# Two more result lanes for the experts of a routed FFN, in a tile that has become free, and two pairs of semaphores merged

## The chip, the cores and the metric

One core of one Trainium2 chip runs the kernel. The metric is the device time of one execution in microseconds: the median of 3 runs of the kernel before is 898.7 us, with 898.57 and 900.42 as the lowest and the highest.

## What is computed

Two layers over x, 8 sequences of 128 tokens with 512 features, 1,024 tokens in all. Layer 0 is a grouped cross attention with rotary positions and 32 heads and then a dequantized sparse linear layer. Layer 1 is a single-head cross attention and then a mixture of experts, which is the part that the change touches:

```python
logits = xf @ gate_w.T
w, idx = jax.lax.top_k(logits, TOP_K)          # TOP_K = 2
w = jax.nn.softmax(w, axis=-1)
combine = jnp.zeros((T, NUM_EXPERTS), dtype=x.dtype).at[jnp.arange(T)[:, None], idx].add(w)
...
    return (acc + c[:, None] * (xf @ W.T + b), None)
```

There are 32 experts with a 512x512 weight each. Every block's result is scaled by the tanh of a gate and added to x.

## The kernel before, in words

The program has two blocks. The first does layer 0's attention. The second, from line 1001 on, does the linear layer, layer 1's attention, the router and the experts. Each engine has its own list of instructions, written out by hand in the order in which it runs them; semaphores order the engines among each other.

The router ranks the tokens of each expert, and a slot holds up to 128 tokens of one expert. 32 slots are the experts' first 128 tokens each, 4 more (ALWAYS = 36) are for experts that have more; further ones run only if needed. For slot k these steps are done:

- GpSimd gathers the slot's token rows from HBM (`take`, L1119) into one of 8 lanes, eight slots ahead.
- SyncE loads the expert's weights (1 MB, L1045) into a ring of twelve buffers.
- TensorE turns the tokens (`turn`, L1716); ScalarE copies their upper part (`turned_upper`, L1217), VectorE subtracts for the lower part (`turned_rest`, L1508). The weights are split in the same way in two halves (`expert_upper`, L1227, and `expert_rest`, L1514).
- TensorE multiplies, twelve matmuls of 128x512 (`multiply`, by `product`, L129 to L131), into one of four banks of PSUM.
- ScalarE copies the bank into a result lane (`keep_result`, L1233). Before, there are four lanes, the four quarters of the tile `loaded`, which held weights earlier in the program.
- GpSimd scatters the lane to its rows in HBM (`give`, L1127). The landing increments that lane's semaphore `y_out`.

`keep_result(k)` waits for the product k and for the scatter of the result that was in the lane before. On ScalarE the order in one slot is: weights of slot k+1 (first half), tokens of k+1, weights of k+1 (second half), result k. During slots 3 to 10 a small copy for the bias (`comb_kept`, L1212) goes ahead of that. VectorE adds a bias tile (`add_bias`, L1426) in each of these slots and does steps for the slots beyond 32 (`far_slots`, `far_places`) in slots 3 to 7, 11 and 12.

On GpSimd the order is: gathers 0 to 3, the combine weights (`combine_weights`, L1098 to L1111), gathers 4 to 7, and then for each k gather k+8 and scatter k. At the end SyncE waits for the scatters of all lanes (`given`), reads the rows back, and VectorE adds them to x with their weights (L1582).

The tile `summed`, two rows of 512 per partition, holds the sums of the linear layer and after that small tables of the router (`before_raw`, `ones_raw`, `weighted`); during the experts nothing of it is used.

Of the kernel before, what the change touches and what calls it, by code (L numbers as in the profile page):

```python
# [4 lines left out]
F32 = mybir.dt.float32  # L5
# [4 lines left out]
ALU = mybir.AluOpType  # L10
ACT = mybir.ActivationFunctionType
# [5 lines left out]
T = NB * S  # L17
E = 512
KC = E // P
# [4 lines left out]
TOP = 2  # L24
# [16 lines left out]
def program(nc, a, out):  # L41

    root = ExitStack()
    with root:
# [3 lines left out]
        def sem(name):  # L48
            return root.enter_context(nc.semaphore(name))
# [101 lines left out]
        loaded = sb("loaded", [P, KC, E])  # L151
# [6 lines left out]
        with ExitStack() as phaseA:  # L158
# [692 lines left out]
        LANES = 4  # L851
# [40 lines left out]
        w_in = [sem(f"w_in{k}") for k in range(AHEAD)]  # L892
        taken = last_xn
        TAKEN = NB
        result = loaded
        xn_rows = nc.dram_tensor("xn_rows", [T, E], F32, kind="Internal").ap()
        picked = nc.dram_tensor("picked", [TOP * T, E], F32, kind="Internal").ap()
        rows_out = sem("rows_out")
# [33 lines left out]
                                    "pkept", "omm", "added"))  # L932
        r_turned, r_kept, r_logits, r_best, r_onehot, r_coded, r_rank, r_place, r_at, r_codes = (
            sem(f"r_{n}") for n in ("turned", "kept", "logits", "best", "onehot", "coded", "rank", "place", "at", "codes"))
        r_exp, r_sum, r_inv, r_wts, r_comb, r_combT, r_combk, r_bias, r_added = (
            sem(f"r_{n}") for n in ("exp", "sum", "inv", "wts", "comb", "combT", "combk", "bias", "added"))
        m_const, constants, exact, m_step, far_counted, far_built, far_at, far_laid, rows_ready, tokens_ready, owners_ready, m_out = (
            sem(n) for n in ("m_const", "constants", "exact", "m_step", "far_counted", "far_built", "far_at", "far_laid",
                             "rows_ready", "tokens_ready", "owners_ready", "m_out"))
        t_in = [sem(f"t_in{k}") for k in range(TAKEN)]  # L940
        y_out = [sem(f"y_out{k}") for k in range(LANES)]
        t_turned, t_hi, t_lo, w_hi_s, w_lo_s, e_half, e_mm, e_kept = (
            sem(n) for n in ("t_turned", "t_hi", "t_lo", "w_hi_done", "w_lo_done", "e_half", "e_mm", "e_kept"))
        y_in = [sem(f"y_in{t}") for t in TILES]
# [46 lines left out]

        def bank_of(k):
            return psum[(6, 7, 4, 2)[k % LANES]][:, :]

        def chosen_y(t):
            return ring[2 + t // 2][:, 2 * (t % 2):2 * (t % 2) + 2, :]

        def after(engine, semaphore, count):

            if count > 0:  # L1000
                engine.wait_ge(semaphore, count)
# [6 lines left out]
        with nc.Block() as block:  # L1008
            @block.sync
            def _(sp):  # L1010
                sp.dma_start(weight[:, :, :], w_parked).then_inc(f_words, 16)
                sp.dma_start(b1[:, :, :], a["b1"]).then_inc(g_bias, 16)
                sp.dma_start(bias[:, :], a["fbias"].partition_broadcast(P)).then_inc(f_small, 16)
                sp.dma_start(w_raw[1], a["wq1"]).then_inc(g_in[1], 16)
                sp.dma_start(gw[:, :, :], a["gw"]).then_inc(g_tables, 16)
                sp.dma_start(c_raw[:, :, :], a["ctx"]).then_inc(g_tables, 16)
                sp.dma_start(numbers[:, :], a["numbers"].partition_broadcast(P)).then_inc(g_tables, 16)
                sp.dma_start(pair_codes[:, :, :], a["pair_codes"]).then_inc(g_tables, 16)
                for k in (*range(EARLY), RING):
                    sp.dma_start(ring[k], a["ew"][k]).then_inc(w_in[k], 16)  # L1020
                sp.wait_ge(f_added, NB)
                sp.dma_start(before_raw[:, :], a["before"]).then_inc(m_const, 16)
                for n in range(3):
                    sp.dma_start(eb_raw[n * NX:(n + 1) * NX, :], a["eb"]).then_inc(m_const, 16)

                def keep_rows(tiles):
                    for t in tiles:
                        sp.wait_ge(ln_norm, 3 * NB + t + 1)
                        sp.dma_start(xn_rows.rearrange("(p t) e -> p t e", t=NB)[:, t, :], last_xn[:, t, :]).then_inc(rows_out, 16)

                sp.wait_ge(g_smm, 2)
                for k in (*range(EARLY, RING - 4), RING - 2, RING - 1):
                    sp.dma_start(ring[k], a["ew"][k]).then_inc(w_in[k], 16)
                keep_rows(TILES)
                sp.wait_ge(g_omm, NB)
                for k in range(RING - 4, RING - 2):
                    sp.dma_start(ring[k], a["ew"][k]).then_inc(w_in[k], 16)

                def weights(k, expert):
                    sp.wait_ge(w_lo_s, 2 * (last_user(k) + 1))  # L1040
                    if isinstance(expert, int):
                        src = a["ew"][expert]
                    else:
                        src = a["ew"][bass.ds(expert, 1)].rearrange("o p c n -> p (o c) n")
                    sp.dma_start(ring[buffer_of(k)], src).then_inc(w_in[buffer_of(k)], 16)  # L1045

                def extra_weights(k):
                    weights(k, sp.value_load(owner_at[0:1, k - NX:k - NX + 1], min_val=0, max_val=NX - 1))

                def given(slots):  # L1050

                    for lane in range(LANES):
                        sp.wait_ge(y_out[lane], 16 * len(range(lane, slots, LANES)))

                for k in range(AHEAD, NX):
                    weights(k, k)
                sp.wait_ge(owners_ready, 1)
                for k in range(NX, ALWAYS):
                    extra_weights(k)
                given(ALWAYS)  # L1060
                with if_needed(sp):
                    for k in REST:
                        extra_weights(k)
                    given(SLOTS)
                for t in TILES:
                    sp.dma_start(chosen_y(t), picked.rearrange("(c p t) e -> p c t e", c=TOP, p=P)[:, :, t, :]).then_inc(y_in[t], 16)
                for first, last in ((0, 3), (3, 6), (6, 8)):
                    sp.wait_ge(y_added2, TOP * last)
                    sp.dma_start(out[:, first:last, :], x[:, first:last, :]).then_inc(m_out, 16)
                sp.wait_ge(m_out, 16 * 3)  # L1070

            @block.gpsimd
            def _(pool):
# [20 lines left out]
                                            pair_codes[:, t, :].unsqueeze(2).broadcast_to([P, TOP, NX]), ALU.mult).then_inc(r_coded, 1)  # L1094

                def combine_weights():
                    pool.wait_ge(r_inv, 1)
                    nc.gpsimd.tensor_tensor(wts[:, :, 0], winv[:, :], gates[:, 3:4].broadcast_to([P, NB]), ALU.mult).then_inc(r_wts, 1)  # L1098
                    pool.wait_ge(r_wts, 1)
                    nc.gpsimd.tensor_tensor(wts[:, :, 1], wts[:, :, 0], ediff[:, :], ALU.mult).then_inc(r_wts, 1)  # L1100
                    pool.wait_ge(r_wts, 2)
                    nc.gpsimd.tensor_tensor(onehot_w[:, :, :, :], onehot[:, :, :, :].bitcast(F32),
                                            wts[:, :, :].unsqueeze(3).broadcast_to([P, NB, TOP, NX]), ALU.mult).then_inc(r_wts, 1)
                    pool.wait_ge(r_wts, 3)
                    nc.gpsimd.tensor_tensor(comb[:, :, :], onehot_w[:, :, 0, :], onehot_w[:, :, 1, :], ALU.add).then_inc(r_wts, 1)
                    pool.wait_ge(r_wts, 4)
                    for n in (0, 2):
                        last = nc.gpsimd.tensor_copy(comb3[:, :, n, :], comb[:, :, :])
                    last.then_inc(r_wts, 1)
                    pool.wait_ge(r_wts, 5)  # L1110
                    nc.gpsimd.tensor_tensor(comb3[:, :, 1, :], comb[:, :, :], comb3[:, :, 0, :].bitcast(F32), ALU.subtract).then_inc(r_comb, 1)  # L1111

                def take(k):

# [7 lines left out]

                def give(k):

                    lane = k % LANES
                    pool.wait_ge(e_kept, k + 1)
                    pool.indirect_dma_start(out=picked, out_offset=bass.IndirectOffsetOnAxis(ap=place_row[:, k:k + 1].bitcast(U32), axis=0),  # L1127
                                            in_=result[:, lane, :], in_offset=None, bounds_check=TOP * T - 1, oob_is_err=False).then_inc(y_out[lane], 16)

                pool.wait_ge(f_added, NB)  # L1130
                nc.gpsimd.memset(ones_raw[:, :], 1.0).then_inc(constants, 1)
# [32 lines left out]
            def _(act):  # L1164
# [62 lines left out]
                    nc.scalar.activation(expert_hi(k)[:, rows, :], ring[buffer_of(k)][:, rows, :], ACT.Copy).then_inc(w_hi_s, 1)  # L1227

                def keep_result(k):
                    lane = k % LANES  # L1230
                    act.wait_ge(e_mm, k + 1)
                    after(act, y_out[lane], 16 * (k // LANES))
                    nc.scalar.activation(result[:, lane, :], bank_of(k), ACT.Copy).then_inc(e_kept, 1)  # L1233

                def one(k, end):
                    if k + 1 < end:
# [81 lines left out]
            def _(dve):  # L1318
# [99 lines left out]
                def invert_sum():  # L1418
                    dve.wait_ge(r_exp, 1)
                    nc.vector.tensor_scalar_add(edp1[:, :], ediff[:, :], 1.0).then_inc(r_sum, 1)  # L1420
                    dve.wait_ge(r_sum, 2)
                    nc.vector.reciprocal(winv[:, :], edp1[:, :]).then_inc(r_inv, 1)

                def add_bias(t):
                    dve.wait_ge(r_bias, t + 1)
# [160 lines left out]
            def _(pe):  # L1586
# [102 lines left out]
                    mm.then_inc(r_codes, 1)  # L1689

                def turn_comb(t):
                    pe.wait_ge(r_comb, 1)
                    after(pe, r_combk, t)
                    nc.tensor.transpose(psum[5][0:3 * NX, 0:P], comb3[:, t, :, :].rearrange("p n e -> p (n e)").bitcast(F32), ident[:, :]).then_inc(r_combT, 1)

# [187 lines left out]
```

## Time and profile before

| what | value |
| --- | --- |
| median of 3 runs | 898.7 us |
| the profiled execution's own time | 898.27 us |
| its span | 896.4 us |
| TensorE matmul busy | 830.5 us (93%) |
| VectorE busy | 654.3 us (73%) |
| ScalarE busy | 396.9 us (44%) |
| GpSimd busy | 431.7 us (48%) |

The profile is of one execution; what its own time has beyond the span lies ahead of and behind the instructions that it shows. Busy shares are means over the whole span; the experts run from about 740 us on. In the time lines a row gives start, duration, engine, line, operation, what it writes and reads, its shape, how many instructions are merged in it, and in brackets the idle time of the engine before it with what ended it.

### The profile page before, as it was taken

The page shows a single profiled execution, that of the slowest core. Times are in us where ns is not written, and L with a number is a line of the kernel's source. Part 1 is how long each engine was busy: PE and PEld are TensorE (multiplying, and loading weights), DVE is VectorE, ACT ScalarE, POOL GpSimd, SP SyncE. Part 2 cuts the span into 40 slices and gives each one's busy share as a digit, 9 for nine tenths or more (in the row PEclk, how much of TensorE's full clock was granted, in tenths as well). Part 3 has the DMA queues.
Part 4 walks back from the last instruction along what each step waited for, and adds up shares of the span by engine and source line. Part 5 has one row for each costly group of instructions (what it writes and reads, how often), then busy time and mean ns, then how long its engine had stood idle before and what let it go on. Part 6 is the DMA issues. An engine that isn't in the chain of part 4 may idle for free. (4 is left out here: it accounts for less than half of the span.)

```text
span 896.4 us, 13107 instructions
## 1 busy us (share of the span) xinstructions
PE 830.5 (93%) x4337; PEld 698.0 (78%) x4337; DVE 654.3 (73%) x1285; ACT 396.9 (44%) x1010; POOL 431.7 (48%) x386
## 2 busy tenths in 40 slices
PE   5889999999999999999999999987989999899980
PEld 4778888888888888888888888766878687678860
DVE  4888788867778867778876788774372667799975
ACT  4744244334335324424434424344124536788970
POOL 5488558336347535436633633402020148777730
PEclk9999999999999999999999999999999969899995
DMA  8401102001101101101300120007100678899607
GB/s 330 167 1 64 55 1 107 12 1 48 72 1 58 59 0 47 71 1 42 122 0 0 51 90 1 1 1 289 58 12 1 264 263 285 285 307 353 230 35 283
DMA packets 25946, 91.13 MB, mean 102 GB/s; under 512 B 6577, under 2 KB 7089, under 8 KB 18849
## 3 DMA queue, kind: packets, MB, share of 16 engines
q1 hardware_dynamic: 19744, 81.00, 24.3%
q0 software_dynamic: 6144, 9.46, 3.0%
q8 instruction: 25, 0.41, 0.2%
q14 instruction: 33, 0.26, 0.1%
HBM read 86.23 MB, written 14.68 MB: 113 GB/s over the span
## 5 line engine op out<-in xcount | busy, mean ns | idle before, releaser
L370 POOL TENSOR_TENSOR qT<-straight,turned 128x512 f32<-128x512 f32 x64 | 83.1, 1300 | 141.5 <-DVE turned L594 141.3
L478 ACT ACTIVATE probs<-bank,negmax 128x128 f32<-128x128 f32 x256 | 90.7, 366 | 136.1 <-DVE negmax L605 136.1
L594 DVE TENSOR_TENSOR turned<-bank,sinT 64x512 f32<-64x512 f32 x160 | 110.2, 689 | 2.2
L129 PE MATMUL bank<-wo_hi,oT_hi 128*128 128x512 f32 x256 | 100.5, 393 | 6.2 <-DVE oT_lo L618 6.2
L129 PE MATMUL bank<-xT_hi,wq_hi 128*128 128x512 f32 x256 | 104.4, 408 | 2.0 <-DVE xT_lo L105 2.0
L131 PE MATMUL bank<-xT_hi,wq_lo 128*128 128x512 f32 x256 | 100.2, 391 | 0.0
L131 PE MATMUL bank<-wo_hi,oT_lo 128*128 128x512 f32 x256 | 99.8, 390 | 0.0
L130 PE MATMUL bank<-wo_lo,oT_hi 128*128 128x512 f32 x256 | 99.8, 390 | 0.0
L130 PE MATMUL bank<-xT_lo,wq_hi 128*128 128x512 f32 x256 | 99.6, 389 | 0.0
L485 ACT ACTIVATE pT_hi<-bank 128x512 fp32r<-128x512 f32 x64 | 38.3, 599 | 128.0 <-PE bank L763 128.0
L592 DVE TENSOR_TENSOR straight<-bank,cosT 128x512 f32<-128x512 f32 x80 | 55.3, 691 | 40.5 <-PE bank L131 36.6
L374 POOL TENSOR_TENSOR probs<-probs,invtotal 128x512 f32<-128x512 f32 x64 | 66.8, 1044 | 21.0 <-DVE invtotal L610 21.0
L1514 DVE TENSOR_TENSOR cT_lo<-ring,cT_hi 128x1024 fp32r<-128x1024 f32 x56 | 68.2, 1218 | 11.6 <-ACT cT_hi L1227 11.6
L601 DVE COPY_PREDICATED_SCALAR bank<-closed_key,masked 128x128 f32 x256 | 71.1, 346 | 0.3 <-issue 0.3
L490 ACT ACTIVATE oT_hi<-bank 128x512 fp32r<-128x512 f32 x64 | 38.7, 604 | 72.4 <-PE bank L131 72.4
L623 DVE SCALAR_TENSOR_TENSOR x<-bank,gates,x 128x512 f32<-128x512 f32 x64 | 47.9, 749 | 31.0 <-PE bank L131 30.9
L756 PE MATMUL bank<-kT,qT 128*128 128x128 f32 x512 | 68.1, 276 | 2.0 <-POOL qT L370 2.0
L756 PEld LDWEIGHTS bank<-kT,qT 128*128 128x128 f32 x512 | 62.2, 192 | 2.8 <-issue 2.0
L129 PE MATMUL bank<-cT_hi,xT_hi 128*128 128x512 f32 x144 | 60.9, 423 | 3.6 <-DVE xT_lo L1508 1.8
L618 DVE TENSOR_TENSOR oT_lo<-bank,oT_hi 128x512 fp32r<-128x512 f32 x64 | 44.3, 691 | 25.0 <-ACT oT_hi L490 23.6
L129 PEld LDWEIGHTS bank<-wo_hi,oT_hi 128*128 128x128 f32 x256 | 48.1, 188 | 17.4 <-DVE oT_lo L618 7.5
L1227 ACT ACTIVATE cT_hi<-ring 128x1024 fp32r<-128x1024 f32 x56 | 59.1, 1056 | 0.0
(229 smaller groups left out, 2079.8 us busy)
## 6 DMA issues: line engine op xcount, KB each, us to landing
ring<-in_ew SPq DMA_DIRECT2D x28, 1024.0 KB, 8.5
raw_big<-in_wq SPq DMA_DIRECT2D x8, 1024.0 KB, 4.7
raw_big<-in_wo SPq DMA_DIRECT2D x8, 1024.0 KB, 4.8
early_w<-in_ew SPq DMA_DIRECT2D x8, 1024.0 KB, 9.1
ring<-picked SPq DMA_DIRECT2D x8, 512.0 KB, 7.3
raw_k<-in_wk SPq DMA_DIRECT2D x8, 256.0 KB, 5.0
ctx_raw<-in_ctxT SPq DMA_DIRECT2D x4, 512.0 KB, 5.9
raw_v<-in_wv SPq DMA_DIRECT2D x8, 256.0 KB, 5.0
```

What stands on the lines that cost most here:

```text
L129: nc.tensor.matmul(out_, hi, r_hi, start=start, stop=False)
L130: nc.tensor.matmul(out_, hi, r_lo, start=False, stop=False)
L131: return nc.tensor.matmul(out_, lo, r_hi, start=False, stop=stop)
L370: nc.gpsimd.tensor_tensor(dst, straight[:, k, :], turned[:, k, :], ALU.add).then_inc(rope_sum, 1)
L374: nc.gpsimd.tensor_tensor(probs[:, u % 2, :, :], probs[:, u % 2, :, :], invtotal[:, u % UNITS, :].unsqueeze(2).broadcast_to([P, GR, S]), A ...
L478: ex = nc.scalar.activation(probs[:, u % 2, h, :], bank_scores[u % 2][:, h * S:(h + 1) * S], ACT.Exp, bias=negmax[:, u % UNITS, h:h + 1], ...
L592: nc.vector.tensor_tensor(straight[:, k, :], bank[:, :], cosT[:, tok], ALU.mult)
L594: last = nc.vector.tensor_tensor(turned[dst, k, :], bank[src, :], sinT[src, tok], ALU.mult)
L601: kept_ = nc.vector.copy_predicated(bank_scores[u % 2][:, h * S:(h + 1) * S], closed_key[:, u, :], masked[:, :].broadcast_to([P, S]))
L756: mm = nc.tensor.matmul(bank_scores[u % 2][:, h * S:(h + 1) * S], qT[:, u // 4, h, q], kT[:, keys], start=True, stop=True)
L1227: nc.scalar.activation(expert_hi(k)[:, rows, :], ring[buffer_of(k)][:, rows, :], ACT.Copy).then_inc(w_hi_s, 1)
L1514: nc.vector.tensor_tensor(expert_lo(k)[:, rows, :], ring[buffer_of(k)][:, rows, :], expert_hi(k)[:, rows, :].bitcast(F32), ALU.subtract).t ...
```

## The change

The result lanes become six: four are the quarters of `loaded`, as before, and two the halves of `summed` (`result_of`). Scatter and copy go by k modulo 6, each lane has its own `y_out`, and the copy of result k waits for the scatter of result k-6. The banks of PSUM stay four. Semaphore `r_inv` is replaced by the third increment of `r_sum`, and `r_comb` by the sixth of `r_wts`.

```diff
-        result = loaded
+        RESULTS = 6
...
-        y_out = [sem(f"y_out{k}") for k in range(LANES)]
+        y_out = [sem(f"y_out{k}") for k in range(RESULTS)]
...
+        def result_of(k):
+            lane = k % RESULTS
+            return loaded[:, lane, :] if lane < KC else summed[:, lane - KC, :]
...
-                    for lane in range(LANES):
-                        sp.wait_ge(y_out[lane], 16 * len(range(lane, slots, LANES)))
+                    for lane in range(RESULTS):
+                        sp.wait_ge(y_out[lane], 16 * len(range(lane, slots, RESULTS)))
...
-                    pool.wait_ge(r_inv, 1)
+                    pool.wait_ge(r_sum, 3)
...
-                    nc.gpsimd.tensor_tensor(comb3[:, :, 1, :], comb[:, :, :], comb3[:, :, 0, :].bitcast(F32), ALU.subtract).then_inc(r_comb, 1)
+                    nc.gpsimd.tensor_tensor(comb3[:, :, 1, :], comb[:, :, :], comb3[:, :, 0, :].bitcast(F32), ALU.subtract).then_inc(r_wts, 1)
...
                 def give(k):
-                    lane = k % LANES
+                    lane = k % RESULTS
                     pool.wait_ge(e_kept, k + 1)
...
-                                            in_=result[:, lane, :], in_offset=None, bounds_check=TOP * T - 1, oob_is_err=False).then_inc(y_out[lane], 16)
+                                            in_=result_of(k), in_offset=None, bounds_check=TOP * T - 1, oob_is_err=False).then_inc(y_out[lane], 16)
...
                 def keep_result(k):
-                    lane = k % LANES
+                    lane = k % RESULTS
                     act.wait_ge(e_mm, k + 1)
-                    after(act, y_out[lane], 16 * (k // LANES))
-                    nc.scalar.activation(result[:, lane, :], bank_of(k), ACT.Copy).then_inc(e_kept, 1)
+                    after(act, y_out[lane], 16 * (k // RESULTS))
+                    nc.scalar.activation(result_of(k), bank_of(k), ACT.Copy).then_inc(e_kept, 1)
...
-                    nc.vector.reciprocal(winv[:, :], edp1[:, :]).then_inc(r_inv, 1)
+                    nc.vector.reciprocal(winv[:, :], edp1[:, :]).then_inc(r_sum, 1)
...
-                    pe.wait_ge(r_comb, 1)
+                    pe.wait_ge(r_wts, 6)
```

No engine's instructions change places; what differs is what they wait for. ScalarE before, from the copy of result 4 to the copy of result 6 (the names after "waits" are the semaphores; the number behind `y_out` is the lane):

```order
L1233 ACTIVATE loaded<-bank 128x512 [waits y_out0,e_mm]
L1212 ACTIVATE combT<-bank 96x128 [waits r_combT]
L1227 ACTIVATE cT_hi<-ring_4191 128x2x512 [waits e_half,w_in6]
L1217 ACTIVATE xT_hi<-bank 128x4x128 [waits e_mm,t_turned]
L1227 ACTIVATE cT_hi<-ring_4191 128x2x512 [waits e_mm]
L1233 ACTIVATE loaded<-bank 128x512 [waits y_out1,e_mm]
L1212 ACTIVATE combT<-bank 96x128 [waits r_combT]
L1227 ACTIVATE cT_hi<-ring_4192 128x2x512 [waits e_half,w_in7]
L1217 ACTIVATE xT_hi<-bank 128x4x128 [waits e_mm,t_turned]
L1227 ACTIVATE cT_hi<-ring_4192 128x2x512 [waits e_mm]
L1233 ACTIVATE loaded<-bank 128x512 [waits y_out2,e_mm]
```

The same place in the change:

```order
L1237 ACTIVATE summed<-bank 128x512 [waits e_mm]
L1216 ACTIVATE combT<-bank 96x128 [waits r_combT]
L1231 ACTIVATE cT_hi<-ring_4191 128x2x512 [waits e_half,w_in6]
L1221 ACTIVATE xT_hi<-bank 128x4x128 [waits e_mm,t_turned]
L1231 ACTIVATE cT_hi<-ring_4191 128x2x512 [waits e_mm]
L1237 ACTIVATE summed<-bank 128x512 [waits e_mm]
L1216 ACTIVATE combT<-bank 96x128 [waits r_combT]
L1231 ACTIVATE cT_hi<-ring_4192 128x2x512 [waits e_half,w_in7]
L1221 ACTIVATE xT_hi<-bank 128x4x128 [waits e_mm,t_turned]
L1231 ACTIVATE cT_hi<-ring_4192 128x2x512 [waits e_mm]
L1237 ACTIVATE loaded<-bank 128x512 [waits y_out0,e_mm]
```

The copies of results 4 and 5 go to the new tile and wait for the product alone; lane 0 is waited for first by the copy of result 6.

## Rows read from the trace of the kernel before

**Rows 1.** Waits from 736 to 875 us: who waited for whom, total, times, longest.

```profile
ACT loaded L1233 <- PE bank L131: 17.9, 30, 3.0
ACT loaded L1233 <- DMA picked<-loaded,place_row: 4.0, 1, 4.0
PE bank L1716 <- DMA words<-xn_rows,place_token: 0.7, 1, 0.7
```

**Rows 2.** Time line of ScalarE: weights 5, result 4, weights 6, results 20 and 35.

```profile
757.95 1.05 ACT L1227 ACTIVATE cT_hi<-ring 128x1024 fp32r<-128x1024 f32 x1
762.96 0.60 ACT L1233 ACTIVATE loaded<-bank 128x512 f32<-128x512 f32 x1 [3.96 <-DMA picked<-loaded,place_row]
...
763.61 1.05 ACT L1227 ACTIVATE cT_hi<-ring 128x1024 fp32r<-128x1024 f32 x1
...
822.35 0.60 ACT L1233 ACTIVATE loaded<-bank 128x512 f32<-128x512 f32 x1 [0.21 <-PE bank L131]
...
871.34 0.60 ACT L1233 ACTIVATE loaded<-bank 128x512 f32<-128x512 f32 x1 [2.73 <-PE bank L131]
```

**Rows 3.** The chain that ended last: scatters of results 0 and 35 (start, us).

```profile
755.49 7.38 DMA picked<-loaded,place_row
...
872.71 3.18 DMA picked<-loaded,place_row
```

**Rows 4.** Stretches: length, busy us of PE, PEld, DVE, ACT, POOL, clock, DMA, GB/s.

```profile
762.00:764.00 2.00, 0.81 (x4) 0.41 (x3) 0.00 (x0) 1.04 (x3) 1.70 (x2) 1.00 0.93 350
...
768.00:770.00 2.00, 2.00 (x6) 1.59 (x5) 1.97 (x5) 1.11 (x2) 1.70 (x2) 0.50 0.80 175
...
776.00:780.00 4.00, 4.00 (x24) 3.26 (x22) 4.00 (x7) 3.65 (x6) 2.92 (x3) 1.00 0.70 234
```

**Rows 5.** Time line of TensorE: end of slot 4, first and last matmul of slot 6.

```profile
758.46 0.39 PE L130 MATMUL bank<-cT_lo,xT_hi 128*128 128x512 f32 x1
758.68 0.39 PE L131 MATMUL bank<-cT_hi,xT_lo 128*128 128x512 f32 x1
...
766.57 0.79 PE L129 MATMUL bank<-cT_hi,xT_hi 128*128 128x512 f32 x1 [1.74 <-ACT loaded L1233]
...
771.43 0.63 PE L131 MATMUL bank<-cT_hi,xT_lo 128*128 128x512 f32 x1
```

**Rows 6.** Time line of VectorE: weights of slots 6, 7 and 8, a bias addition.

```profile
764.69 1.23 DVE L1514 TENSOR_TENSOR cT_lo<-ring,cT_hi 128x1024 fp32r<-128x1024 f32 x1 [2.94 <-ACT cT_hi L1227]
...
768.46 1.22 DVE L1514 TENSOR_TENSOR cT_lo<-ring,cT_hi 128x1024 fp32r<-128x1024 f32 x1
...
772.50 0.69 DVE L1426 TENSOR_TENSOR x<-bank,x 128x512 f32<-128x512 f32 x1 [1.09 <-PE bank L1701]
...
774.30 1.23 DVE L1514 TENSOR_TENSOR cT_lo<-ring,cT_hi 128x1024 fp32r<-128x1024 f32 x1 [0.78 <-ACT cT_hi L1227]
```

**Rows 7.** Time line of GpSimd: scatters 2, 3, 12, 13, 17 and 27.

```profile
761.77 1.03 POOL L1127 DMA_INDIRECT picked<-loaded,place_row  x1 [0.30 <-issue]
...
764.44 1.01 POOL L1127 DMA_INDIRECT picked<-loaded,place_row  x1 [0.31 <-issue]
...
795.00 1.44 POOL L1127 DMA_INDIRECT picked<-loaded,place_row  x1 [0.30 <-issue]
...
799.00 1.43 POOL L1127 DMA_INDIRECT picked<-loaded,place_row  x1 [0.31 <-issue]
...
814.92 1.43 POOL L1127 DMA_INDIRECT picked<-loaded,place_row  x1 [0.31 <-issue]
...
847.64 1.30 POOL L1127 DMA_INDIRECT picked<-loaded,place_row  x1 [0.31 <-issue]
```

**Rows 8.** DMA issues: gathers from 742 to 846 us, scatter 18; median us to landing.

```profile
words<-xn_rows,place_token POOLq DMA_INDIRECT x32, 6.8
...
picked<-loaded,place_row POOLq DMA_INDIRECT x1, 9.1
```

More of the change, by code:

```diff
@@ L934, in program @@
             sem(f"r_{n}") for n in ("turned", "kept", "logits", "best", "onehot", "coded", "rank", "place", "at", "codes"))
-        r_exp, r_sum, r_inv, r_wts, r_comb, r_combT, r_combk, r_bias, r_added = (
-            sem(f"r_{n}") for n in ("exp", "sum", "inv", "wts", "comb", "combT", "combk", "bias", "added"))
+        r_exp, r_sum, r_wts, r_combT, r_combk, r_bias, r_added = (
+            sem(f"r_{n}") for n in ("exp", "sum", "wts", "combT", "combk", "bias", "added"))
         m_const, constants, exact, m_step, far_counted, far_built, far_at, far_laid, rows_ready, tokens_ready, owners_ready, m_out = (
```

## The prediction

> **What bounds the kernel now.** I read the trace in five steps, each narrower than the last: the list of waits, the time lines of ScalarE and TensorE, the table of stretches with the clock, the time line of VectorE, and at the end GpSimd's time line with the landing times. The page's shares (table above) put TensorE first, but a share says nothing about one late buffer, so I begin with the list of waits in the expert part. There ScalarE's copies of expert results wait 30 times for TensorE, 17.9 us in all, as they should, and once for a scatter that empties a result lane: 4.0 us [rows 1]. That single wait is the target of this change. Everything else in the list is either small or a wait of an engine that is not the last.
>
> ScalarE's time line shows where it is. The upper part of expert 5's weights ends at 757.95 + 1.05 = 759.00, and then the copy of result 4 starts only at 762.96, released by the scatter [rows 2]. The chain of waits agrees: the scatter of result 0 was issued at 755.49 and took 7.38 us to land, which is 762.87 [rows 3]. It is lane 0's first reuse, and it is late because GpSimd issues nine gathers and the combine weights ahead of its first scatter, while the copy of result 0 had long been done.
>
> The stall costs more than its own length. TensorE ran its last matmul of expert 4 at 758.68, had expert 5 ready, and then nothing: it was busy 0.81 of 2.00 us from 762 to 764, and after this pause the granted clock stood at 0.50 (1.2 GHz of 2.4) in 768 to 770, against 1.00 before and later [rows 4]. Expert 6's twelve matmuls, 766.57 to 771.43, follow each other at 4.86/11 = 0.44 us; at the full clock the step is 0.23 (758.68 minus 758.46) [rows 5]. So the two effects on TensorE are 3.96 us of wait and 11 x 0.21 = 2.3 us of half clock, 6.3 together.
>
> But TensorE does not set the pace here. From 776 to 780 VectorE is busy 4.00 of 4.00 us [rows 4]: with the bias additions and the bookkeeping for far slots it needs some 4 us per expert (774.30 - 768.46 less its two waits of 1.09 and 0.78 is 3.97 [rows 6]). So the gain has to be read from VectorE's idle time, not from TensorE's.
>
> **The change, part by part.** *Six lanes.* The copy of result k now waits for the scatter of result k-6, not k-4. Copies 4 and 5 wait for no scatter at all. Copy 4 starts when ScalarE is free and TensorE done, at 758.68 + 0.39 = 759.07 [rows 5], 3.9 us earlier. Queued behind it on ScalarE were expert 6's weights: before, they ended at 763.61 + 1.05 = 764.66 [rows 2]; now near 761.
>
> VectorE then: its first instruction on expert 6 started at 764.69 after 2.94 us idle, so VectorE itself was free at 761.75, later than the new 761 [rows 6]. This idle time goes whole: 2.94. Next it waited 1.09 us at 772.50 for a bias product of TensorE, which sat behind the half-clock matmuls. With the shift, expert 6's matmuls run from about 763.6 to 766.4 at full clock, and VectorE wants that product at 772.50 - 1.09 - 2.94 = 768.5: this idle time goes too. The last, 0.78 us at 774.30, was for ScalarE, which was behind the same slow expert; it goes as well [rows 6]. The sum on VectorE: 2.94 + 1.09 + 0.78 = **4.8 us**. From 774.30 on VectorE has no idle time until TensorE takes over the chain again, so this is what arrives there, and what follows is the same work shifted as a whole. Between 4.8 (VectorE) and 6.3 (TensorE) I take 4.8, because VectorE is the engine with no slack in that stretch, and keep 6.3 as the end of the range.
>
> *What is late next.* Copy 6 now waits for the scatter of result 0, which lands at 762.87 [rows 3]; TensorE finishes expert 6 at about 766.4, so there are 3.5 us of margin. Copy 8 needs the scatter of result 2, issued at 761.77; with the longest landing time of the loop, 9.1 us, that is 770.9 [rows 7, 8], and copy 8 comes two such experts of 3.97 after copy 6, near 774. GpSimd keeps a backlog, though: in the kernel before it caught up only because the loop stood still. Scatter 4 comes no sooner than 764.44 + 2.67 (a pair, below) = 767.1 [rows 7], 8.0 after copy 4 starts at 759.07; if that lag stays, 8.0 + 9.1 = 17.1 us have to fit under six experts at the later pace, 6 x (871.34 - 822.35)/15 = 19.6 us [rows 2]. They fit, with 2.5 us over. With four lanes, 13.1, they would not.
>
> The gathers could also be next: TensorE waited 0.7 us for one just before the stall [rows 1]. Gather k+8 is issued ahead of scatter k, so gather 8 went out before 755.49, and with the median landing of 6.8 us [rows 8] it is there at about 762.3; TensorE wants it near 766. Not on the path; if it were, the 0.7 of that earlier wait is the price.
>
> *Merged semaphores and the second tile.* GpSimd's first combine step waits for the third increment of a semaphore where it waited for the first of another, and TensorE's transposes for the sixth: the same instructions release them, none is added. The copy to the other tile is the same copy of 128x512. SyncE's end wait has two lanes more, but it goes through them in order and the last result is in the last lane, so the added waits are past when it gets there; behind it stands the last landing of 3.18 us as before [rows 3]. All of it together: nothing.
>
> The sum: 4.8 us off. The profiled execution took 898.27 us, 0.43 below the median of the runs; from its own time the sum gives 893.5, from the median 898.7 it gives **893.9**, which I predict for the median.
>
> **The rivals.** *GpSimd gets slower and the wait comes back later.* One pair of gather and scatter took 764.44 - 761.77 = 2.67 us while VectorE stood idle, its scatter 1.01; beside a VectorE that never rests it took 799.00 - 795.00 = 4.00, the scatter 1.44 [rows 7]. The change removes the idle time in which GpSimd was quick. At 4.00 per pair from scatter 2 on, scatter 14 is issued at 761.77 + 12 x 4.00 = 809.8 and lands, at 9.1, at 818.9; copy 20 wants its lane at 822.35 - 4.8 = 817.6 [rows 2]. A wait of 1.3 us, and if the clock falls again 2.3 more: 1.2 to 3.5 us of the gain are left, 895.2 to 897.5. Against it: from scatter 3 to scatter 12 the nine pairs took (795.00 - 764.44)/9 = 3.40 us each, waits included, less than the loop's 3.97, so GpSimd should gain on the copies first.
>
> The Trainium skill, "SBUF — State Buffer", section "Who interferes with whom", has a rule that speaks for this rival and so against the change: a VectorE instruction with two inputs in SBUF contends with a GpSimd instruction that reads SBUF, and whoever issues first keeps the port. The trace agrees that these issues stretch, from 1.01 to 1.44 us. By the rule at its fullest the time would be this rival's.
>
> *GpSimd becomes the bound: slower.* If the pair stayed at 4.00 also from scatter 14 to scatter 27, where the loop settles at 3.27 per expert, every copy would wait for its lane. Thirteen pairs x 0.73 = 9.5 us and the 1.3 from above are 10.8 lost against 4.8 gained: 6.0 slower, 904.7. The point at which it turns: a pair of 3.27 + (4.8 - 1.3)/13 = 3.54 us. Against it stands that from scatter 17 to scatter 27 GpSimd issued a pair each (847.64 - 814.92)/10 = 3.27 us [rows 7], as fast as the loop, with VectorE nearly full.
>
> *The wait was not the reason.* If something else released copy 4 at 762.96, or another late buffer holds the loop until the same moment, nothing changes: 898.7. Landing and release lie 0.09 us apart, which leaves little for it.
>
> *TensorE's share arrives whole.* If VectorE's small steps slide into its new gaps, the full 6.3 comes off: 892.4.
>
> **How the numbers follow.** What a measurement here can tell from no change is about 0.2%, 1.8 us. The forecast, 4.8 off, gets 0.74; the whole 6.3 gets 0.04; the wait that comes back later 0.12, of which four fifths still are faster by over 1.8; no effect 0.06; GpSimd as the bound 0.04. Faster: 0.74 + 0.04 + 0.10 = 0.88. Same: 0.06 + 0.02 = 0.08. Slower: 0.04. The range goes from the full 6.3 off, less the 0.4 by which the profiled execution lay under the median, 892.0, to the middle of the returning wait, 896.4.
>
> **What would show it.** Right: no wait of ScalarE for a scatter, copy 4 near 759.1, the granted clock at 1.00 through 764 to 772, VectorE without idle time from about 762 to 790, and expert 8's weights started on VectorE near 769.5. Scatters trail their copies by 5 to 9 us in the middle of the loop. Wrong: a wait for a scatter at copies 6 to 20, a second stretch at clock 0.50, or the chain of waits running through GpSimd; then the sum of 4.8 is cut by that wait and its clock.

## The result and the profile after

The changed kernel took 895.61 us as the median of 10 runs (893.46 to 898.77), the kernel before 899.82 us in 10 runs beside it (898.56 to 901.12). The ratio is 0.9961, with a 95% interval of 0.9945 to 0.9976: 3.5 us faster, between 2.2 and 5.0. Two later sets gave 0.9951 [0.9933, 0.9969] and 0.9954 [0.9936, 0.9973].

The profiled execution of the changed kernel took 898.36 us, 0.1 us more than the profiled one of before (898.27). Read as a whole it would say that nothing was won; read by stage it says something else. Its page and its waits from 735 to 885 us (who waited for whom, total, times, longest) first:

```profile
span 896.6 us, 13106 instructions
...
ACT loaded L1237 <- PE bank L131: 11.4, 23, 2.0
ACT summed L1237 <- PE bank L131: 5.6, 10, 2.7
```

ScalarE's copies of results now go to two tiles, and no copy waits for a scatter any more; the wait of 4.0 us of [rows 1] is gone. ScalarE's time line, copies of results 0, 3, 4 and 35:

```profile
748.76 0.60 ACT L1237 ACTIVATE loaded<-bank 128x512 f32<-128x512 f32 x1 [1.45 <-PE bank L131]
...
758.58 0.60 ACT L1237 ACTIVATE loaded<-bank 128x512 f32<-128x512 f32 x1
762.11 0.60 ACT L1237 ACTIVATE summed<-bank 128x512 f32<-128x512 f32 x1
...
869.99 0.60 ACT L1237 ACTIVATE summed<-bank 128x512 f32<-128x512 f32 x1 [2.73 <-PE bank L131]
```

Copy 4 comes 3.53 us after copy 3. From copy 0 to copy 35 the loop takes 869.99 - 748.76 = 121.2 us. In the kernel before, copy 0 was at 744.78 and copy 35 at 871.34 [rows 2], 126.6 us. So the loop gained **5.3 us**, but in this execution it also began 4.0 us later. 1.0 us of that was there by 681 us, about half of it from the linear layer, where the granted clock was 0.83 in the mean of 600 to 620 us, against 0.91 in the kernel before. Where the rest comes from stands in the table of stretches (length, busy us of TensorE, its weight loads, VectorE, ScalarE, GpSimd, clock, DMA, GB/s), in the router stage, ahead of the first changed lane. Before:

```profile
716.00:720.00 4.00, 2.62 (x23) 2.42 (x22) 3.44 (x17) 2.66 (x6) 2.89 (x7) 1.00 1.01 365
```

After:

```profile
716.00:720.00 4.00, 4.00 (x22) 4.00 (x20) 3.48 (x15) 2.47 (x6) 2.34 (x7) 0.50 1.02 389
```

About as many instructions ran (22 matmuls against 23), but the granted clock had already fallen to 0.50, where in the execution before it still stood at 1.00. The end of the program added another 1.5 us (26.6 from copy 35 to the end of the span, against 25.1): the last scatter took 3.71 us to land instead of 3.18 [rows 3], and the read back in the chain that ended last took 7.36 instead of 3.76.

```profile
871.36 3.71 DMA picked<-summed,place_row
...
877.23 7.36 DMA ring<-picked
```

The mean clock of single runs suggests that the early fall is not in every one: 3 of these 10 runs lie at 0.964 with 898.36 to 898.77 us, 7 at 0.970 to 0.973 with 893.46 to 895.85.

### The profile page after: what moved, and what is told of

Read it like the earlier page. It is cut to its first block and busy times, and to the rows that moved or that the text cites. A ratio compares the mean times of both kernels' runs of the same rounds, so it can differ in the third digit from the quotient of the medians.

```text
span 896.6 us, 13106 instructions
## 1 busy us (share of the span) xinstructions
PE 833.8 (93%) x4337; PEld 701.8 (78%) x4337; DVE 654.1 (73%) x1285; ACT 397.5 (44%) x1010; POOL 438.2 (49%) x386
```

## The experiments

**Four lanes: the merged semaphores alone.**

```diff
-        RESULTS = 6
+        RESULTS = 4
```

> The changed kernel with four lanes: only the merged semaphores are left of the change. Lane theory: the wait of some 4 us at the copy of result 4 is back, the time is that of before within 0.2% (0 us, at most 1 either way). Rival, that the merged semaphores bring part of the gain: 1 us or more faster than before.

Ratio 1.0000 [0.9983, 1.0016]. ScalarE's copies 3 and 4:

```profile
754.78 0.60 ACT L1237 ACTIVATE loaded<-bank 128x512 f32<-128x512 f32 x1
763.30 0.60 ACT L1237 ACTIVATE loaded<-bank 128x512 f32<-128x512 f32 x1 [4.22 <-DMA picked<-loaded,place_row]
```

The wait is back, the loop takes 126.7 us (copies 0 and 35 at 744.95 and 871.66), and the merged semaphores are worth nothing that can be measured (1.5 us either way by the interval).

**Five lanes.**

```diff
-        RESULTS = 6
+        RESULTS = 5
```

> Five lanes: copy 4 waits for no scatter, copy 5 waits for the scatter of result 0, which in the profile of before lands at 762.87, against 762.6 at which expert 5 would be done. Lane theory: the wait shrinks to under 1 us and nearly all of the gain of six lanes stays, 3.5 to 5 us faster than before. Rival, that each lane pays its share (two lanes, two halves): about 2 us faster.

Ratio 0.9980 [0.9959, 1.0002]; the loop takes 122.2 us (745.00 to 867.18), so 4.4 of the 5.3 us are there with one lane more, not half. The whole time does not show it: the ratio stands for 1.8 us, below the 3.5 to 5 expected, and its interval includes no change. What the sixth lane adds is seen in four short waits:

```profile
785.36 0.60 ACT L1237 ACTIVATE loaded<-bank 128x512 f32<-128x512 f32 x1 [0.54 <-DMA picked<-loaded,place_row]
...
807.85 0.60 ACT L1237 ACTIVATE loaded<-bank 128x512 f32<-128x512 f32 x1 [0.58 <-DMA picked<-loaded,place_row]
...
815.02 0.60 ACT L1237 ACTIVATE summed<-bank 128x512 f32<-128x512 f32 x1 [1.06 <-DMA picked<-summed,place_row]
818.23 0.60 ACT L1237 ACTIVATE loaded<-bank 128x512 f32<-128x512 f32 x1 [0.23 <-DMA picked<-loaded,place_row]
```

**Four lanes, scatter 0 earlier.** In the kernel before, on GpSimd:

```diff
-                for k in range(FIRST_TAKES, TAKEN):
+                for k in range(FIRST_TAKES, FIRST_TAKES + 2):
                     take(k)
                 for k in range(ALWAYS):
-                    if k + TAKEN < ALWAYS:
-                        take(k + TAKEN)
                     give(k)
+                    if k + FIRST_TAKES + 2 < ALWAYS:
+                        take(k + FIRST_TAKES + 2)
```

> The kernel before with four lanes, but GpSimd issues two gathers instead of five between the combine weights and the first scatter, and from then on scatter k ahead of gather k+6. Late scatter theory: scatter 0 is issued near 750.5 instead of 755.5 and lands near 758, before copy 4 wants the lane at 759.1; the wait is gone without a new lane and 3.5 to 5 us come off, as with six lanes. Rival, that four lanes are too few in themselves: waits of about a microsecond stay and under 2 us come off. Rival, that gathers six ahead come late: TensorE waits for tokens, and less than 2 us come off or it is slower.

Ratio 0.9977 [0.9961, 0.9992]. ScalarE's copies 0, 3, 4 and 35, four lanes and no wait for a scatter:

```profile
748.31 0.60 ACT L1233 ACTIVATE loaded<-bank 128x512 f32<-128x512 f32 x1 [1.44 <-PE bank L131]
...
758.19 0.60 ACT L1233 ACTIVATE loaded<-bank 128x512 f32<-128x512 f32 x1
761.72 0.60 ACT L1233 ACTIVATE loaded<-bank 128x512 f32<-128x512 f32 x1
...
870.17 0.60 ACT L1233 ACTIVATE loaded<-bank 128x512 f32<-128x512 f32 x1 [2.73 <-PE bank L131]
```

GpSimd, gathers 4 and 5 and scatter 0:

```profile
749.26 1.08 POOL L1119 DMA_INDIRECT words<-xn_rows,place_token  x1 [0.16 <-issue]
750.65 1.34 POOL L1119 DMA_INDIRECT words<-xn_rows,place_token  x1 [0.30 <-issue]
752.29 1.47 POOL L1127 DMA_INDIRECT picked<-loaded,place_row  x1 [0.30 <-ACT loaded L1233]
```

Scatter 0 goes out 4.0 us after copy 0 starts, against 10.7 before (755.49 - 744.78), and the loop takes 121.9 us (748.31 to 870.17) with the old four lanes. The whole time shows less of it: by the ratio 2.1 us (0.7 to 3.5), where 3.5 to 5 were expected. This execution, too, began its loop late (748.31, with the clock at 0.50 from 716 on); why the other runs show less than the loop gained is open.

**Both together.** The same edit in the changed kernel.

> Six lanes and the early scatter together. If both remove one and the same wait, they do not add up: the time from the first to the last copy of a result stays at 121.3, within 0.6, as with six lanes alone. If the lag of GpSimd behind the loop costs something else beside that wait: 1 us or more less.

Ratio 0.9964 [0.9944, 0.9985], loop 868.62 - 746.49 = 122.1 us, 0.8 more than the 121.3 of six lanes alone and so a little outside the 0.6 expected, on the side that speaks against a second gain. Both remove one and the same wait.

**Three lanes.** The other direction.

```diff
-        RESULTS = 6
+        RESULTS = 3
```

> The changed kernel with three lanes. Lane theory: copy 3 waits for the scatter of result 0, about 8 us instead of 4 and with the clock falling behind it, so at least 4 us slower than before; and three experts of 3.27 us are 9.8, about what a scatter's lag of 2 and landing of 7 to 9 take, so more waits follow through the loop: 4 to 20 us slower than before. Rival, that the wait at copy 4 had another cause than the number of lanes: within 1 us of before.

Ratio 1.0062 [1.0043, 1.0082], 5.6 us slower. Copy 3 waits as forecast, and four later ones about a microsecond each:

```profile
763.40 0.60 ACT L1237 ACTIVATE loaded<-bank 128x512 f32<-128x512 f32 x1 [8.77 <-DMA picked<-loaded,place_row]
...
845.82 0.60 ACT L1237 ACTIVATE loaded<-bank 128x512 f32<-128x512 f32 x1 [1.45 <-DMA picked<-loaded,place_row]
```

**A smaller bias addition**, to see whether VectorE sets the pace after the stall. The changed kernel adds only 8 of 512 columns of the experts' bias.

```diff
-                    nc.vector.tensor_tensor(x[:, t, :], psum[3][:, :], x[:, t, :], ALU.add).then_inc(r_added, 1)
+                    nc.vector.tensor_tensor(x[:, t, 0:8], psum[3][:, 0:8], x[:, t, 0:8], ALU.add).then_inc(r_added, 1)
```

> Six lanes, but the experts' bias is added to the first 8 of 512 columns only: the rest of that addition is left out, so VectorE has some 0.45 us less to do in each of the slots 3 to 10. If VectorE sets the pace there, the copies of results 3 to 11, 3.45 to 4.04 us apart in the changed kernel's profile, come near TensorE's own 3.46 apart and 1.5 to 3 us come off against six lanes alone. If TensorE sets it: 0 to 0.5.

Ratio to before 0.9936 [0.9916, 0.9956]. The copies come 3.53 us apart, one after the other, and the loop falls from 121.2 to 118.9 us (748.40 to 867.25). Copies 0, 4, 5, 6 and 35:

```profile
748.40 0.60 ACT L1237 ACTIVATE loaded<-bank 128x512 f32<-128x512 f32 x1 [1.46 <-PE bank L131]
...
761.73 0.60 ACT L1237 ACTIVATE summed<-bank 128x512 f32<-128x512 f32 x1
765.26 0.60 ACT L1237 ACTIVATE summed<-bank 128x512 f32<-128x512 f32 x1
768.79 0.60 ACT L1237 ACTIVATE loaded<-bank 128x512 f32<-128x512 f32 x1
...
867.25 0.60 ACT L1237 ACTIVATE summed<-bank 128x512 f32<-128x512 f32 x1 [2.74 <-PE bank L131]
```

The loop is 2.4 us shorter, 1.7 of them from copy 3 to copy 11 (28.15 against 29.88). So VectorE's additions set the pace there, as the forecast had it.

**The kernel before again, and the changed one twice more.**

> The kernel before, unchanged, for the spread of its runs and their clocks. If the clock of the router stage falls at another moment from run to run whatever the kernel, runs of this kernel too show two levels of mean clock and 3 to 4 us between them. If that came with the change, this kernel's runs stay at one level.

> The changed kernel, unchanged. Of its ten runs three had a mean clock of 0.964 and times of 898.4 to 898.8, the others 0.970 to 0.973 and 893.5 to 895.9. If the moment at which the router stage's clock falls varies by itself, the same two levels show again, in other shares, and runs of the higher clock are 4.5 to 5.5 us under runs of the kernel before at its higher clock.

> The changed kernel a third time, beside the two above on one chip, for more runs and clocks. Loop theory: from the first to the last copy of a result 121.3 again, whatever the clock in the router stage does; the whole time on two levels, as far apart as the router stage's clock makes them, some 3.5 us.

The kernel before: 897.04 to 903.44 us in 12 runs, clocks 0.962 to 0.971. Neither forecast for it holds: its runs are spread, and not on one level or two. Copies 0, 4 and 35 of the profiled one, with the wait again and 126.8 us for the loop:

```profile
746.41 0.60 ACT L1233 ACTIVATE loaded<-bank 128x512 f32<-128x512 f32 x1 [1.46 <-PE bank L131]
...
765.11 0.60 ACT L1233 ACTIVATE loaded<-bank 128x512 f32<-128x512 f32 x1 [4.59 <-DMA picked<-loaded,place_row]
...
873.20 0.60 ACT L1233 ACTIVATE loaded<-bank 128x512 f32<-128x512 f32 x1 [2.73 <-PE bank L131]
```

This loop began 1.6 us later than in the first profile of this kernel, and not by an early fall in the router stage: there the clock held until after 722 us. It had a mean of 0.93 in the first 50 us of the program, against 1.00. So a run's mean clock adds up several stages.

The changed kernel: 892.46 to 897.29 in 8 runs and 892.38 to 898.66 in 12, loop 121.4 and 121.5. The two levels are there again, 9 of these 20 runs at clocks of 0.964 or 0.965 and 897.4 us in the mean, 11 at 0.971 to 0.976 and 894.0. The upper clocks lie 4.7 and 4.3 us under the runs of the kernel before, on the same chip, whose clock was 0.970 or more; 4.5 to 5.5 were expected for the first. Its profiled executions here had clocks of 0.975 and 0.974 and fell, as before, near 721. These executions are the ones to lay beside [rows 2, 4, 6]. The first again, copies 0, 3, 4 and 35:

```profile
744.72 0.60 ACT L1237 ACTIVATE loaded<-bank 128x512 f32<-128x512 f32 x1 [1.48 <-PE bank L131]
...
754.62 0.60 ACT L1237 ACTIVATE loaded<-bank 128x512 f32<-128x512 f32 x1
758.94 0.60 ACT L1237 ACTIVATE summed<-bank 128x512 f32<-128x512 f32 x1
...
866.09 0.60 ACT L1237 ACTIVATE summed<-bank 128x512 f32<-128x512 f32 x1 [2.73 <-PE bank L131]
```

VectorE there, the first weights of slots 6, 7 and 8:

```profile
761.53 1.22 DVE L1518 TENSOR_TENSOR cT_lo<-ring,cT_hi 128x1024 fp32r<-128x1024 f32 x1
...
765.29 1.22 DVE L1518 TENSOR_TENSOR cT_lo<-ring,cT_hi 128x1024 fp32r<-128x1024 f32 x1
...
769.09 1.21 DVE L1518 TENSOR_TENSOR cT_lo<-ring,cT_hi 128x1024 fp32r<-128x1024 f32 x1
```

And the stretch in which the clock had stood at 0.50:

```profile
768.00:772.00 4.00, 4.00 (x21) 3.12 (x19) 4.00 (x7) 3.46 (x6) 3.39 (x3) 1.00 1.03 399
```

**Fill matmuls in the router stage**, in six lanes, after each of six steps of that stage.

```diff
                     codes(t - 2)
+                    if t == 2:
+                        pe.wait_ge(g_added, NB - 1)
+                    fill(6, 2)
```

> Six lanes, and in the router stage two more fill matmuls in each of six steps (their result is used by nothing), on a bank that is free there. The granted clock falls there at 716 to 721 us and stays at 0.50 until the fill matmuls ahead of the experts. If the small matmuls of that stage leave the array too idle and fill keeps the clock up: clock 1.00 from 716 to 738, and 3 to 8 us faster than six lanes alone. If fill only lengthens the work: the clock falls as before and 2 to 5 us are lost.

Ratio to before 0.9976 [0.9949, 1.0003]. In the profiled run the clock held longer:

```profile
720.00:724.00 4.00, 3.58 (x30) 3.40 (x30) 1.87 (x11) 2.51 (x5) 2.85 (x7) 1.00 1.00 360
```

It stood at 1.00 until after 728, against 721 without fill. But copy 0 came at 745.21, no earlier than the 744.72 without fill, and the runs spread from 892.05 to 902.91. Neither forecast holds: the clock is kept for some microseconds and, in this execution, the fill uses up what that saves.

**Bias tiles in later slots**, a version that could beat six lanes. Slots 17, 19, ... 31 instead of 3 to 10; `comb_kept`, `turn_comb`, `expert_bias` and `add_bias` ask `BIAS_OF`, and the waits that order the shared bank and tiles are turned round.

```diff
-        COMB = 3
+        BIAS_OF = {17 + 2 * t: t for t in range(NB)}
...
                     if piece == 0:
+                        dve.wait_ge(r_wts, 6)
...
-                    pe.wait_ge(rows_ready, 1)
+                    pe.wait_ge(rows_ready, 2)
                     after(pe, r_added, t)
...
                 def far_rows():
-                    pe.wait_ge(r_added, NB)
+                    pe.wait_ge(rows_ready, 1)
```

> Six lanes, and the eight bias tiles of the experts move from slots 3 to 10, where VectorE is full, to slots 17, 19, ... 31, where TensorE sets the pace and VectorE rests 0.2 to 0.4 us per slot. From the run with a small bias addition: slots 3 to 10 lose up to 3 to 4 us (TensorE's bias product goes too); the later slots pay 8 x 0.3 us for the products. If VectorE's slack there takes the additions: the time from the first to the last copy of a result falls from 121.3 to 119 or 120. If it does not (0.6 us of addition against 0.2 to 0.4 of rest in two slots): 121 to 123.

Ratio to before 0.9958 [0.9941, 0.9975], median 895.19 us against 896.13 of six lanes alone on the same chip: not to be told apart. Its loop takes 120.6 us (745.13 to 865.68), 0.9 less and between the two forecasts. Copies 3 to 11 need 3.1 us less than in the run beside it (26.95 against 30.05), and copies 17 to 35 2.6 us more (61.69 against 59.14), most of it given back.

## Why the prediction was right, and where it was off

**The wait.** Copy 4 was forecast at 759.07; it came at 758.94 in the execution whose loop began with that of before (744.72 and 744.78). Four lanes bring the wait back, three double it, and an earlier scatter removes it with four lanes. That the late first scatter held lane 0 is shown.

**VectorE's sum.** Forecast were 4.8 us, with the weights of slot 8 near 769.5. They came at 769.09, 5.2 earlier than the 774.30 of [rows 6]; the start of slot 6 moved by 3.2 and not 2.94 (761.53), and the other two idle times went, with their last tenths, because instructions that follow each other without idle time overlap a little (761.53 + 1.22 is 762.75, and the next began at 762.66). The loop as a whole gained 5.1 to 5.3. The clock stood at 1.00 through 764 to 772.

**TensorE's sum.** The 6.3 did not arrive because it was misread. The prediction took ScalarE's wait of 3.96 us for TensorE's and let TensorE stand still from expert 4 on. In the kernel before TensorE ran the whole of expert 5 in that time. Its first and last matmul, and the bias product after it:

```profile
759.61 0.47 PE L129 MATMUL bank<-cT_hi,xT_hi 128*128 128x512 f32 x1
...
762.23 0.39 PE L131 MATMUL bank<-cT_hi,xT_lo 128*128 128x512 f32 x1
763.81 0.47 PE L1701 MATMUL bank<-eb,combT 96*128 96x512 f32 x1 [1.19 <-issue]
```

It was idle for 1.19 us there and for 1.74 ahead of slot 6 [rows 5]. With the 2.3 of half clock that is 5.2, about what the loop gained. So the two engines' sums do not lie apart as the forecast thought, and the loop's gain alone does not tell which engine had the last word; that VectorE sets the pace after the stall is what the smaller bias addition shows.

**The size of the whole.** This is the term that was mis-sized: the prediction carried 4.8 us from the loop to the end as if all else stayed put. The median gives 4.2, the ratio 3.5, all 30 runs of the changed kernel against 105 of the one before 3.8 in the mean (895.74 and 899.52). What the loop gained beyond that, if it gained as much in the untraced runs, was lost outside the loop, where the change moves no instruction. Two things vary there. One is the clock ahead of the loop. The three traced executions with mean clocks of 0.964 to 0.966 (the changed kernel's first, the early scatter, the small bias addition) are the ones whose clock fell between 715 and 716 in the router stage; in all others it fell at 721 or later. By its mean clock, 12 of the 30 runs of the changed kernel are of that kind (0.964 or 0.965, 896.8 to 898.8 us; the others 0.970 to 0.976, 892.4 to 895.9). The other is the landings at the end: from copy 35 to the end of the span it was 25.1 and 24.9 us in the two executions of before, 26.6, 25.9 and 24.8 in the three of the changed kernel. That either costs the changed kernel more than the one before was not shown: no traced execution of the kernel before fell early, and its mean clocks, which its stall lowers too, do not sort its runs. Why the moment varies stays open.

That the median still lies in the range is in part luck. The upper end, 896.4, was set for a wait that comes back later, and none came; no term stood for what varies outside the loop, and that is what used the room.

**The rivals.** GpSimd did get slower, as the first rival had it. Scatters 2 and 3 in the repeated run of the changed kernel:

```profile
761.62 2.02 POOL L1131 DMA_INDIRECT picked<-loaded,place_row  x1 [0.30 <-issue]
...
765.68 1.71 POOL L1131 DMA_INDIRECT picked<-loaded,place_row  x1 [0.31 <-issue]
```

That is a pair of 4.06 us where it was 2.67 before [rows 7]. It did not gain on the copies as I had argued. The forecast's lag was 8.0; in the repeated run scatter 4 followed copy 4 by 10.5, the lag stayed between 9.7 and 10.8 up to scatter 12, and from scatter 14 to 27 it was 7.2 to 7.6, where the kernel before had 1.4 to 2.7. But the lanes held. Scatter 14 was the worst: issued 7.2 us after its copy began, it took 10.7 to land, 1.9 us before its lane was wanted by copy 20. The forecast had left 2.5. Copy 14, scatter 14, its us to landing, copy 20:

```profile
797.25 0.60 ACT L1237 ACTIVATE loaded<-bank 128x512 f32<-128x512 f32 x1 [2.02 <-PE bank L131]
...
804.47 1.44 POOL L1131 DMA_INDIRECT picked<-loaded,place_row  x1 [0.30 <-ACT summed L1237]
...
picked<-loaded,place_row POOLq DMA_INDIRECT x1, 10.7
...
817.11 0.60 ACT L1237 ACTIVATE loaded<-bank 128x512 f32<-128x512 f32 x1 [0.21 <-PE bank L131]
```

With five lanes the same sum is over by up to a microsecond, which is the four short waits. The pair did not stay at 4.06, the loop settled at 3.27 per slot, and GpSimd kept up: the slower case did not come.

**Nothing for the rest.** Merged semaphores: nothing that can be measured, as forecast. A copy to the other tile takes the same 0.60 us.

## What to carry to other kernels

A ring of buffers needs as many lanes as the lag of its drain plus its landing time, divided by the pace of the loop, and the sum has to be taken where it is largest, not where it has settled: at the start, while the draining engine still has other work queued, it was 10.8 + 7.5 us, in the middle 7.2 + 10.7. Before adding lanes, look whether the first drain can be issued earlier: here that removed the same wait with no lane more, though the whole time showed less of it. And read a change of half a per cent in the stage where it acts, from one fixed instruction to another, beside the total: the loop took 126.6 to 126.8 us in three traces with the wait and 121.2 to 121.5 in three without it, while single runs of one and the same kernel lay 6 us apart.

## What the runs showed of the hardware

- Once behind, GpSimd did not catch up by itself while it had gathers to issue: its pairs of gather and scatter followed each other with gaps of 0.30 us and took as long as the loop's own period, 3.27, so that the lag stayed at 7.2 to 7.6 us for fourteen slots. It had come down to that from 10 only where the loop slowed, with copies 13 and 14 at 4.0 and 5.0 us behind the ones before them. In the kernel before, where the loop stood still and VectorE was idle for 3 us, the lag had come down from 9.8 at scatter 3 to 1.9 at scatter 6.
- The Trainium skill, "SBUF — State Buffer", section "Who interferes with whom", states that a VectorE instruction with two inputs in SBUF contends with a GpSimd instruction that reads SBUF, and infers that a tensor_tensor does not hold up descriptor generation. Here the issue of a scatter took 1.03 us beside an idle VectorE [rows 7] and up to 2.02 beside back-to-back tensor_tensor instructions; which part of the issue was held, no run shows.
- A pause on TensorE cost more than its length here: 1.19 and 1.74 us of idle time, with short matmuls between, were followed by eleven steps of 0.44 us instead of 0.23 at a granted clock of 0.50; in the changed kernel, without the pause, the clock stood at 1.00 there.
- In the repeated run of the changed kernel, scatters of one tile took 5.0 to 10.7 us to land up to scatter 23 and 2.3 to 4.3 after it; the last load of expert weights, issued at 828.3, landed at 840.6.
